# Relu, split, transposes and gram in one pass with a shifted mean, and the first batch loaded during the last paths

## The edit

In the second stage the statistics over all chunks go away. The channel means of chunk 0 alone serve as a shift: a diagonal and a product of ones spread it to a row on all partitions, and VectorE subtracts the row from each transposed chunk as it copies it from PSUM. `y2_t` has a 129th column of ones, so the gram also sums the shifted values, and the mean's remainder (`delta2`) and the square that the covariance lacks are put in afterwards. ScalarE writes the relu to `y2_c` in a ring of four, the transposes read it there, VectorE makes the high part and GpSimd the low part from it.

The chunks of image 0 are loaded while the last paths are computed, into the place of `y2_lo`, each whole. After the fourth normalisation they are split chunk by chunk in a ring of three, and only `t` is projected from them. `v` of image 0 is made between the scores of its first chunk, from values loaded back from the spill, as for the later images.

```diff
@@ -259,12 +263,13 @@
-    xp_f = [place(f"xp_f{i}", [PART, HALVES, PIECE], at=scores_at + i * 3 * HALVES * PIECE * 4)
-            for i in range(2)]
-    xp_hi = [place(f"xp_hi{i}", [PART, HALVES, PIECE], F32R,
-                   at=scores_at + (i * 3 + 1) * HALVES * PIECE * 4) for i in range(2)]
-    xp_lo = [place(f"xp_lo{i}", [PART, HALVES, PIECE], F32R,
-                   at=scores_at + (i * 3 + 2) * HALVES * PIECE * 4) for i in range(2)]
+    xp_f = place("xp_f", [PART, NCH, HALVES, CHUNK], at=pad_at[1])
+    xp_at = pad_at[1] + NCH * wide
+    xp_hi = [place(f"xp_hi{i}", [PART, HALVES, CHUNK], F32R, at=at)
+             for i, at in enumerate((xp_at, xp_at + 2 * wide, o_at))]
+    xp_lo = [place(f"xp_lo{i}", [PART, HALVES, CHUNK], F32R, at=at)
+             for i, at in enumerate((xp_at + wide, xp_at + 3 * wide, xn_hi_at))]
+    assert xp_at + 4 * wide <= xv_at
...
@@ -563,9 +537,21 @@
+            def load_first(j):
+                sp.dma_start(xp_f[:, j], s_spill[:, :, j * CHUNK:(j + 1) * CHUNK])\
+                  .then_inc(xp_loaded[j // (NCH - 1)], 16)
+            for b in range(BATCH):
+                sp.wait_ge(staged_in[b], 16 * 3 * BLOCKS * NCH)
+            sp.wait_ge(s_stored[0], 16 * NCH)
+            for j in range(NCH - 1):
+                load_first(j)
             for b in range(BATCH):
                 finish(NCH - 1, b, sums_after(NALL - BATCH + b + 1, N_DVE - 1), False)
+                if b == 1:
+                    sp.wait_ge(s_stored[0], 16 + 16 * NCH)
+                    load_first(NCH - 1)
...
@@ -621,29 +607,25 @@
-            def spill_piece(q):
-                sp.wait_ge(xp_split, q + 1)
-                w = PIECES[q]
+            load_residual(0)
+            for j in range(NCH):
+                sp.wait_ge(xp_split, j + 1)
                 for t, spill in ((xp_hi, hi_spill), (xp_lo, lo_spill)):
-                    sp.dma_start(spill[:, :, q * PIECE:q * PIECE + w],
-                                 t[q % 2][:, :, 0:w].bitcast(F32)).then_inc(xp_spilled[q % 2], 16)
-            for q, w in enumerate(PIECES):
-                if q >= 2:
-                    spill_piece(q - 2)
-                sp.dma_start(xp_f[q % 2][:, :, 0:w],
-                             s_spill[:, :, q * PIECE:q * PIECE + w]).then_inc(xp_loaded[q % 2], 16)
-            load_residual(0)
-            sp.wait_ge(xp_spilled[0], 2 * 16)
-            for at in range(SKIPPED, SKIPPED + 2):
-                load_query(0, at)
-            for q in range(len(PIECES) - 2, len(PIECES)):
-                spill_piece(q)
-            for i in range(2):
-                sp.wait_ge(xp_spilled[i], 2 * 2 * 16)
+                    sp.dma_start(spill[:, :, j * CHUNK:(j + 1) * CHUNK],
+                                 t[j % XP_RING][:, :, :].bitcast(F32))\
+                      .then_inc(xp_spilled[j % XP_RING], 16)
+                if 2 <= j < 2 + XP_RING:
+                    sp.wait_ge(xp_spilled[j - 2], 2 * 16)
+                    if j < 4:
+                        load_query(0, SKIPPED + j - 2)
+                    if j >= 3:
+                        load_values(0, j - 3)
+            for i in range(XP_RING):
+                sp.wait_ge(xp_spilled[i], 2 * 16 * ((NCH - 1 - i) // XP_RING + 1))
             sp.dma_start(xn[:, :, :], s_spill[:, :, NCH * CHUNK:(NCH + 1) * CHUNK])\
               .then_inc(xn_loaded, 16)
+            for q in range(2, VGROUPS):
+                load_values(0, q)
...
@@ -704,6 +686,16 @@
+            pool.wait_ge(bn2_ready, 1)
+            pool.memset(y2_t[:, :, :, PART:PART + 1], 1.0).then_inc(ones_set, 1)
+            with pool.Fori(0, NCH) as j:
+                for b in range(BATCH):
+                    px = bass.ds(j * CHUNK, CHUNK)
+                    pool.wait_ge(y2_hi_done, j * BATCH + b + 1)
+                    pool.tensor_tensor(y2_lo[:, b, px], y2_c[:, b],
+                                       y2_hi[:, b, px].bitcast(F32), ALU.subtract)\
+                        .then_inc(y2_split, 1)
+            pool.wait_ge(y2_split, BATCH + NALL)
...
@@ -810,15 +802,11 @@
-                    A(chunk_of(b, j), chunk_of(b, j), ACT.Relu, bias=c1("bias2"), scale=c1("scale2"))\
+                    act.wait_ge(y2_turned, j * BATCH + b + 1)
+                    act.wait_ge(y2_split, j * BATCH + b + 1)
+                    A(y2_c[:, b], chunk_of(b, j), ACT.Relu, bias=c1("bias2"), scale=c1("scale2"))\
                         .then_inc(y2_act, 1)
-            act.wait_ge(y2_mean, 1)
-            with act.Fori(0, NCH) as j:
-                for b in range(BATCH):
-                    act.wait_ge(y2_turned, j * BATCH + b + 1)
-                    A(y2_c[:, b], chunk_of(b, j), ACT.Identity, bias=c1("neg_mean2"))\
-                        .then_inc(y2_centred, 1)
...
@@ -874,22 +862,18 @@
-            units = proj_units()
-            at = 0
-            for q, w in enumerate(PIECES):
-                act.wait_ge(xp_loaded[q % 2], (q // 2 + 1) * 16)
-                for k in range(HALVES):
-                    A(xp_f[q % 2][:, k, 0:w], xp_f[q % 2][:, k, 0:w], ACT.Identity,
-                      bias=c1("bias4", 2)[:, k:k + 1], scale=c1("scale4", 2)[:, k:k + 1])\
-                        .then_inc(xp_normed, 1)
-                for u in (u for u in units if u[0] == q - 1):
-                    act.wait_ge(proj_done, at + 1)
-                    A(u[2], ps_unit(at, u), ACT.Copy).then_inc(proj_hi, 1)
-                    at += 1
-            for u in (u for u in units if u[0] == len(PIECES) - 1):
-                act.wait_ge(proj_done, at + 1)
-                A(u[2], ps_unit(at, u), ACT.Copy).then_inc(proj_hi, 1)
-                at += 1
+            for j in range(NCH + 1):
+                if j < NCH:
+                    act.wait_ge(xp_loaded[j // (NCH - 1)], 16 if j == NCH - 1 else 16 * (NCH - 1))
+                    for k in range(HALVES):
+                        A(xp_f[:, j, k], xp_f[:, j, k], ACT.Identity,
+                          bias=c1("bias4", 2)[:, k:k + 1], scale=c1("scale4", 2)[:, k:k + 1])\
+                            .then_inc(xp_normed, 1)
+                for h in range(HALVES if j else 0):
+                    u = HALVES * (j - 1) + h
+                    act.wait_ge(proj_done, u + 1)
+                    A(t_hi[:, h, (j - 1) * CHUNK:j * CHUNK], ps[:, u % SRING, 0:CHUNK], ACT.Copy)\
+                        .then_inc(proj_hi, 1)
...
@@ -945,12 +929,14 @@
+                    if n == 0 and i == (xp_at - scores_at) // (CHUNK * 4):
+                        for r in range(XP_RING):
+                            act.wait_ge(xp_spilled[r], 2 * 16 * ((NCH - 1 - r) // XP_RING + 1))
                     evac(n, i, n * NMT)
-                    if before is not None and i >= V_FIRST:
+                    if i >= V_FIRST:
                         v_high(before, i - V_FIRST)
-                if before is not None:
-                    for v in range(V_STEPS, NMT):
-                        v_high(before, v)
+                for v in range(V_STEPS, NMT):
+                    v_high(before, v)
...
@@ -1056,43 +1040,45 @@
+            dve.wait_ge(y2_act, 1)
+            link(dve.bn_stats(stats_at(0, 0), y2_c[:, 0]))
+            link(dve.bn_aggr(mean_var[:, 0], stats[:, 0, 0]))
+            link(dve.tensor_scalar(shift_diag[:, :], ident[:, :], mean_var[:, 0, 0:1], None, ALU.mult))
+            dve.sem_inc(shift2_ready, 1)
+            link(dve.tensor_scalar(w_shift[:, :], w3_t[:, :], mean_var[:, 0, 0:1], None, ALU.mult))
+            dve.wait_ge(shift2_spread, 1)
+            link(copy(shift_row[:, :], ps[0:QSUB, 5, 0:PART]))
             with dve.Fori(0, NCH) as j:
                 for b in range(BATCH):
                     n = j * BATCH + b
                     dve.wait_ge(y2_act, n + 1)
-                    dve.bn_stats(stats_at(0, n), chunk_of(b, j)).then_inc(y2_stats, 1)
-            dve.wait_ge(y2_stats, 2 * NALL)
-            link(dve.bn_aggr(mean_var[:, 0], all_stats))
-            link(dve.tensor_scalar(c1("neg_mean2"), mean_var[:, 0, 0:1], -1.0, None, ALU.mult))
-            dve.sem_inc(y2_mean, 1)
-            with dve.Fori(0, NCH) as j:
-                for b in range(BATCH):
-                    n = j * BATCH + b
-                    copy(y2_hi[:, b, bass.ds(j * CHUNK, CHUNK)], chunk_of(b, j))\
+                    copy(y2_hi[:, b, bass.ds(j * CHUNK, CHUNK)], y2_c[:, b])\
                         .then_inc(y2_hi_done, 1)
                     dve.wait_ge(y2_turned, BATCH + n + 1)
                     dve.wait_ge(gram_free, n + 1)
-                    copy(y2t_slot(b), ps[0:QSUB, b, :]).then_inc(y2_t_ready, 1)
-                    dve.wait_ge(y2_hi_done, n + 1)
-                    dve.tensor_tensor(y2_lo[:, b, bass.ds(j * CHUNK, CHUNK)], chunk_of(b, j),
-                                      y2_hi[:, b, bass.ds(j * CHUNK, CHUNK)].bitcast(F32),
-                                      ALU.subtract).then_inc(y2_split, 1)
-            cov, wcov, wmean = tmp[0], tmp[1], tmp[3]
```

(175 more changed lines are left out.)

2 lines of the change are left out of this document (removed).

## The computation

```python
# layer 0: x is (4, 256, 56, 56), P = 32 paths of H_DIM = 4 channels
y = jnp.einsum('bchw,kc->bkhw', x, w1) + b1[None, :, None, None]
y = jax.nn.relu(_bn_nchw(y, g1, be1))
y = lax.conv_general_dilated(y, w2, window_strides=(1, 1), padding=[(1, 1), (1, 1)],
                             feature_group_count=P, dimension_numbers=('NCHW', 'OIHW', 'NCHW'))
y = y + b2[None, :, None, None]
y = jax.nn.relu(_bn_nchw(y, g2, be2))
y = y.reshape(B, P, H_DIM, Hh, Ww)
y = jnp.einsum('bphxy,pch->bpcxy', y, w3) + b3[None, :, :, None, None]
y = jax.nn.relu(_bn_paths(y, g3, be3))        # mean and variance of each path and channel
s = jnp.sum(y, axis=1) + x
x = _bn_nchw(s, g4, be4)
# layer 1
q, k, v = (jnp.einsum('oc,bcn->bon', W, x.reshape(B, C, N)) for W in (Wq, Wk, Wv))
attn = jax.nn.softmax(jnp.einsum('bon,bom->bnm', q, k), axis=-1)
out = gamma * jnp.einsum('bcm,bnm->bcn', v, attn).reshape(B, C, H, W) + x
```

## The kernel as it stood

| | us |
|---|---|
| median of 3 runs | 2990.94 |
| the profiled execution's own time | 2993.52 |
| its span in the profile | 2991.7 |
| TensorE (PE) busy | 2769.1 (93%) |
| VectorE (DVE) busy | 2269.2 (76%) |
| ScalarE (ACT) busy | 1695.2 (57%) |
| GpSimd (POOL) busy | 1476.3 (49%) |

### Profiler output for the unedited kernel

One profiled execution on the slowest core, in us unless ns is written; L12 is line 12 of the kernel. 1 busy time (PEld: TensorE's weight loads), 2 busy tenths in 40 slices (PEclk: granted clock), 3 DMA queues, 4 the chain that ended last, 5 costly groups with the idle time before them and its releaser, 6 DMA issues.

```text
span 2991.7 us, 47074 instructions
## 1 busy us (share of the span) xinstructions
PE 2769.1 (93%) x12817; PEld 2341.4 (78%) x12817; DVE 2269.2 (76%) x3380; ACT 1695.2 (57%) x3114; POOL 1476.3 (49%) x1005
## 2 busy tenths in 40 slices
PE   6996688888888699999999999999999999999997
PEld 3885455556665589899889999989898888899996
DVE  3416799999999668777867787776877776677777
ACT  4314455555553456666656666655666665666665
POOL 3000799999996024444524445451444443344445
PEclk9998798888887799999999999999999999999998
DMA  6000222222221401111241111133111124000000
GB/s 191 0 0 0 63 59 71 73 76 66 73 77 34 178 32 62 53 45 43 80 148 50 44 55 62 43 115 102 62 43 55 43 69 139 28 26 25 25 25 19
DMA packets 120961, 183.48 MB, mean 61 GB/s; under 512 B 22498, under 2 KB 110882, under 8 KB 120866
## 3 DMA queue, kind: packets, MB, share of 16 engines
q1 hardware_dynamic: 120866, 182.32, 19.4%
HBM read 111.57 MB, written 51.38 MB: 54 GB/s over the span
## 4 chain that ended last, share of the span: by engine, by line
PE 74%; issue 11%; DVE 9%; ACT 2%; POOL 1%; DMA 1%; SPq 1%; DVEq 1%; POOLq 0%; ACTq 0%
PE ps L1332 73%; DVE buf L1140 5%; DVE p_lo L1213 1%; POOL buf L730 1%; DVE p_f L1280 1%; DMA x_ring<-in_x 1%; ACT path_w L830 1%; DMA xq_lo<-lo_spill 1%; SPq L485 0%; PE ps L1567 0%; DVEq L1129 0%; ACT y_raw L813 0%; PE ps L1418 0%; DVE y_hi L981 0%; DVE y_lo L1077 0%
## 5 line engine op out<-in xcount | busy, mean ns | idle before, releaser
L757 POOL TENSOR_TENSOR p_sum<-p_f,p_sum 128x448 f32<-128x448 f32 (+1 forms) x644 | 761.2, 1182 | 677.6 <-DVE p_lo L1213 675.3
L1332 PE MATMUL ps<-staged,path_w 98*128 98x448 f32 x1792 | 557.9, 452 | 110.4 <-DVE buf L1140 82.2
L1140 DVE SCALAR_TENSOR_TENSOR buf<-ps,buf 128x896 f32<-128x896 f32 x625 | 631.6, 1083 | 17.1 <-PE ps L1332 13.0
L1206 DVE TENSOR_TENSOR row_max<-ps,row_max 128x448 f32<-128x448 f32 (+1 forms) x644 | 399.4, 620 | 310.5 <-ACT scores L905 309.9
L1332 PEld LDWEIGHTS ps<-staged,path_w 98*128 98x128 f32 x1792 | 372.7, 229 | 295.3 <-DVE buf L1140 237.7
L932 ACT ACTIVATE p_hi<-p_f 128x448 fp32r<-128x448 f32 (+1 forms) x700 | 404.0, 577 | 335.3 <-PE ps L1332 330.3
L1213 DVE TENSOR_TENSOR p_lo<-p_f,p_hi 128x448 fp32r<-128x448 f32 (+1 forms) x700 | 545.1, 779 | 2.7 <-ACT p_hi L932 0.9
L1332 PE MATMUL ps<-p_hi,v_hi 128*128 128x448 f32 (+1 forms) x1400 | 524.4, 375 | 17.5 <-DVE p_lo L1213 17.1
L730 POOL TENSOR_TENSOR buf<-buf,buf 128x896 f32<-128x896 f32 x243 | 513.1, 2112 | 33.9 <-ACT buf L859 14.4
L1332 PE MATMUL ps<-xq_hi,t_hi 128*128 (+3 forms) x1400 | 528.3, 377 | 0.9 <-DVE v_lo L1178 0.9
L1332 PE MATMUL ps<-p_lo,v_hi 128*128 128x448 f32 (+1 forms) x1400 | 514.0, 367 | 0.0
(11 more groups left out here) (178 smaller groups left out, 2763.9 us busy)
## 6 DMA issues: line engine op xcount, KB each, us to landing
xq_hi<-hi_spill SPq DMA_DIRECT2D x43, 448.0 KB, 4.0
xq_lo<-lo_spill SPq DMA_DIRECT2D x43, 448.0 KB, 4.6
x_ring<-in_x SPq DMA_DIRECT2D x28, 448.0 KB, 4.3
staged<-y_hi SPq DMA_DIRECT2D x224, 56.0 KB, 1.9
x_again<-in_x SPq DMA_DIRECT2D x28, 448.0 KB, 3.5
s_spill<-buf SPq DMA_DIRECT2D x28, 448.0 KB, 3.2
x_res<-s_spill SPq DMA_DIRECT2D x28, 448.0 KB, 4.2
out<-o_buf SPq DMA_DIRECT2D x28, 448.0 KB, 2.9
```

The source lines that it names most:

```text
L757: pool.tensor_tensor(p_sum[0:m, :], p_f[0:m, i % FRING], (p_f[0:m, 0] if i == 1 else p_sum[0:m, :]), ALU.add)\
L1140: dve.scalar_tensor_tensor(acc, ps[:, s:s + 2, 0:CHUNK], 0.0, acc if i or like else x_again[0][:, :, :], ALU.max, ALU.add).then_inc(dve_re ...
L1206: dve.tensor_tensor(row_max[0:m, :], ps[0:m, i % SRING, 0:CHUNK], scores[0:m, 0] if i == 1 else row_max[0:m, :], ALU.max)\
L1332: return nc.tensor.matmul(out, lhsT, rhs, start=start, stop=stop)
```

## Expected

Dependencies, not a busy engine, were taken to set the end of two stretches: 20 us less in the second stage and 12.5 at image 0, together about 32, giving 2959 us, between 2951 and 2969.

## Measured

Change in run time: -1.1%.

The kernel with the change takes 2961.65 us, the median of 4 runs (2958.8 to 2962.95), against 2991.88 us (2990.79 to 2994.1) for the kernel before in the same comparison. The ratio is 0.9892, with a 95% interval from 0.988 to 0.9905: 30.2 us less. The profiled execution spans 2960.9 us, 30.8 less than before.

What follows compares the result with a forecast made beforehand.

Steps and rivals of the forecast that it cites:

- one step on what bounds the projection: Image 0's projection: with value products moved among the scores, it becomes VectorE-bound at 2.9 us a chunk.
- The main cause: Second stage, coefficients to first gram product: the shift needs one chunk only, so that product comes near 246.2, 19.3 us less.
- The pace of the gram: Gram loop: VectorE loses 0.62 us a chunk; a four-chunk turn falls from 6.77 to about 6.4 us, TensorE's issue; gives 2.6.
- about 1.2 us for a subtraction: Gram loop: GpSimd's low-half subtraction takes about 1.2 us, under the 1.6 of a chunk.
- The rival: Gram loop: GpSimd and VectorE's casts block each other, subtraction 3.2 us, 93 us not 71, about 3000 us; slower: chance 0.03.
- The tail: End of the second stage: extra products, a square and a subtraction cost about 1.9 us.
- Image 0: Stretch from batch 0's load to the first attention stage: 12.5 us less in sum.
- 5.0 for the load: Start of image 0: the load of batch 0, 5.0 us, leaves the path.
- the smaller first piece: Start of image 0: first normalisation and split are half as large, about 2.3 us less.
- 13.4 less 8 of waits: Around image 0's 64.4 us of products: 13.4 us of waits and low clock, 8 taken to remain with value products among scores.

## Review

### Why the prediction was right

Forecast were 2959 us, 32 us less; measured were 2961.65 us, 30.2 less. The direction and both main causes were right: a pass that TensorE had to wait for, and a load and an idle stretch around image 0. Several sizes were off and their errors partly cancel, 1.5 us more than forecast in the second stage and 1.5 less at image 0, and one step on what bounds the projection missed.

**The main cause.** Seven tenths of the gain, 21.5 of the 30.8 us in the profiles, come from the second stage of layer 0. Before, relu and statistics of all 28 chunks had to end before the first chunk could be centred, so the first product of the gram (the covariance of the 128 channels) came 24.4 us after the coefficients. With the mean of the first chunk as shift it comes after 5.8 us, 18.6 us less; 19.3 were forecast. With this half of the change alone the kernel took 2973.21 us against 2996.83, and its second stage lasted 60.5 us in place of 81.9. With the low halves put back on VectorE, the stage still lasted only 64.3 us, so 17.6 of the 21.5 us need no work moved to GpSimd: they are the pass that nothing waits for any more.

**The pace of the gram.** The step was that a turn of four chunks falls from 6.77 to about 6.4 us and gives 2.6 us in all. It fell to 6.09, and the gram took 4.8 us less. The mechanism was right (VectorE's 0.62 us for the low half paced it: with it back a turn took 6.68 us), the floor was set too high. The one wait of TensorE left in a turn is 0.34 us, so its own work takes 5.75 us a turn, 1.44 a chunk.

**GpSimd.** It was taken to need about 1.2 us for a subtraction; it took 1.40, and VectorE's cast to the high half went from 389 to 437 ns. Neither engine reaches the 1.52 us that a chunk takes in the loop, so neither shows in the chain. The margin is small: GpSimd worked 5.66 of the 6.09 us of a turn, just under TensorE's 5.75. The rival, in which each subtraction takes 3.2 us and paces all, did not occur.

**The tail.** Extra products, a square and a subtraction were put at 1.9 us; the tail grew by 1.8.

**Image 0.** 12.5 us were forecast for the stretch from the last coefficient to the first maxima spread, 11.0 were measured (88.4 to 77.4); the forecast's own terms (5.0 for the load, 2.3 for the smaller first piece, 13.4 less 8 of waits) add up to 12.7. The start was right: TensorE began 3.3 us after the coefficient in place of 10.6. With the chunks loaded only then, the stretch was 81.9 us, so the early load is worth 4.5; the smaller first piece gives 2.2 (5.40 to 3.25 us from its normalisation to the first product). Of the 4.5 us, 3.9 pass before TensorE's first product, and 0.6 are slower first products.

From TensorE's start to the spread of the maxima the stretch fell from 77.8 to 74.1 us, 3.7 less where 5.4 were forecast. Before and after (window, its length, then busy us of TensorE's products, its weight loads, VectorE, ScalarE and GpSimd; at the end the granted clock, DMA share and GB/s):

```profile
1004.26:1082.06 77.80, 70.84 (x389) 64.75 (x389) 42.67 (x71) 35.09 (x69) 0.00 (x0) 0.95 0.40 143
```

```profile
976.05:1050.10 74.05, 68.92 (x388) 62.41 (x389) 42.24 (x76) 36.62 (x73) 0.00 (x0) 0.98 0.65 217
```

TensorE's idle time fell only from 7.0 to 5.1 us. At the end, between the last score and the first spread, 2.7 us of it became 0.5, as products of `v` now fill the wait for the maxima; in the projection itself it rose from 4.2 to 4.6. That share of the `v` products is read from the two traces; it was not run by itself. The other 1.9 us are products that ran faster, and that is not shown to be the change's. The kernel in which only the second stage was changed handles image 0 as before, and there the part took 76.0 us with the same 7.0 us idle, and the whole stretch 86.6. Most of the difference to 88.4 is clock: after the same 2.7 us without products, the granted clock fell to 0.79 in one profile and stayed at 1.00 in the other, over the same 50 products (the kernel before first):

```profile
1023.00:1031.00 8.00, 7.99 (x50) 7.72 (x51) 4.02 (x9) 2.91 (x8) 0.00 (x0) 0.79 0.61 208
```

```profile
1001.65:1008.17 6.52, 6.51 (x50) 6.25 (x51) 3.84 (x9) 2.87 (x8) 0.00 (x0) 1.00 0.45 140
```

So the gain at image 0 is 9.2 us against one profile of the old handling and 11.0 against the other, and the forecast of 12.5 was too high against both.

The step that missed was "the projection becomes VectorE-bound at 2.9 us a chunk", with 8 us of waits and low clock around 64.4 us of products. They came to 9.7 us (74.1 less 64.4): 5.1 of idle time, and 4.6 in which products ran slower than that. VectorE was close to being the bound, busy for 5.6 of every 6.4 us, but it did not set the pace. The projection went in pairs of chunks at 6.4 us, 3.2 each, in a ring of latencies that the chain after shows:

```profile
984.02 2.70 PE ps L1308 x12
986.74 0.55 ACT t_hi L875
987.29 1.31 ACT xp_f L869 x2
988.62 0.64 DVE xp_hi L965
989.28 1.10 DVE xp_lo L1168
990.43 2.73 PE ps L1308 x12
```

ScalarE takes the high half of one chunk's result before it normalises the next chunk, although that chunk lies in memory; VectorE and then TensorE wait for it. VectorE waited 0.67 us for ScalarE in such a turn:

```profile
988.62 0.63 DVE L965 CAST xp_hi<-xp_f 128x896 fp32r<-128x896 f32 x1 [0.67 <-ACT xp_f L869]
```

**What was not forecast.** The rest of the span was counted as unchanged. In the profiles it is 1.9 us longer (0.3 at the start, 0.4 in the paths, 1.2 in attention). Attention took 1909.6 to 1913.0 us in six profiles of kernels whose attention is the same. The kernel before has the shortest, but with either half of the change alone it was as long as, or longer than, with both (1911.2 and 1912.4 against 1910.8), and whole executions of the kernel before differ by up to 10 us on one chip (2990.4 to 3000.74). Whether 1 us of it is real stays open.

**GpSimd beside VectorE.** The Trainium skill, page "GPSIMD Engine Reference", section "Specifications", has GpSimd's memory interfaces shared with VectorE, with contention from VectorE's instructions in a two-port mode or with two SBUF inputs. The trace agrees on VectorE's side: three of its first five casts beside GpSimd took 0.72, 0.77 and 1.01 us, and with the low halves back on VectorE all 28 took about 0.39. On GpSimd's side it is not isolated: a subtraction took from 1.13 to 1.72 us, 1.40 on average, and an addition of the same shape 1.17 in attention, but VectorE works beside both. The rival of the forecast was of this kind, and at the size measured it stayed under the pace of the loop.

### What to carry to other kernels

A second pass whose only reason is a mean can be had in the first one, if a rough shift is known early and the remainder is put right in the small matrices at the end: look in the chain for a pass in which TensorE does nothing. Work handed to a slower engine costs nothing while it stays under the pace of the loop, but what it gives is only the distance to the next bound (3.9 us here), so work out that bound from TensorE's issue before expecting more. When pieces get smaller, follow one piece around all engines: the order of two operations on an engine with idle time can set the pace. ScalarE was busy 4.4 of 6.4 us in the projection and still stood in the chain; another order was not run, and VectorE's 0.67 us of waiting in such a turn of two chunks is all that it could win before VectorE is the bound, by estimate. And before a gain of a microsecond or two is read from two profiles, compare the granted clock of the same products in both.

### What the runs showed of the hardware

A subtraction with one input in PSUM and a broadcast row in SBUF cost VectorE what a plain copy from PSUM costs (688 and 687 ns for 112 x 512 float32), so the shift was free. The Trainium skill, page "VectorE: DVE Perf Modes", section "Why PSUM operands drop a tier", holds float32 operations on PSUM to one element a cycle. The rows agree in so far as the subtraction is no slower than the copy, and both take 1.34 ns a column where the cast between buffers in SBUF takes 0.87 (389 ns for 448 columns).

GpSimd disturbed VectorE's cast in the first turn and hardly after it. The slowest (start us, us, engine, line, operation):

```profile
251.65 1.01 DVE L965 CAST y_hi<-y_c 128x448 f32 x1
```

From the second turn on no cast took over 0.43 us. The same cast took 389 ns on average before, where GpSimd was idle, and 388 with the low halves on VectorE. And with all seven chunks of image 0 loaded only after the last coefficients, beside the spills, the 16 DMA engines were busy for 0.97 of 32 us at 328 GB/s, and TensorE's part of the stretch grew by only 0.6 us, all of it in the first twelve products, at a granted clock of 0.50 against 0.60.

The granted clock over the same code is not the same in each execution; 0.50 in these rows is the lower of its two levels (1.2 GHz), and 1.00 the upper (2.4). After the same 10.6 us without a product, at 0.50, TensorE's first products at image 0 had 0.57 over 5.7 us in the profile of the kernel before, and 0.73 over 5.3 us in the one with only the second stage changed.
